# Graph attention on 8 cores: other PSUM banks, a later flush and D masks on VectorE for chunk 14

**Profile.** How to read it: one execution, slowest core, us unless ns; L and a number is a source line. 1 busy time by engine, 2 the same in 40 slices (tenths; PEclk the granted TensorE clock), 3 DMA queues, 4 the chain that set the end, 5 groups by cost and what they waited for, 6 DMA issues and landing times.

```text
span 893.5 us, 24265 instructions; the slowest of 8 cores (884.0 to 893.5 us)
## 1 busy us (share of the span) xinstructions
PE 728.3 (82%) x10782; PEld 677.8 (76%) x10782; DVE 701.3 (78%) x1277; ACT 179.7 (20%) x394; POOL 232.7 (26%) x127
## 2 busy tenths in 40 slices
PE   7987978898887788688788879788887878888893
PEld 2676878798887778687778868787877877777873
DVE  0499859798796888878788796878788687868967
ACT  3678970101010101001020200101020010102025
POOL 0000004333233150604215060521507061330600
PEclk9999999999999999999999999999999999999897
DMA  9979999999999999999999999999999999999900
GB/s 270 341 228 307 339 343 336 325 337 331 338 332 329 337 318 344 339 293 343 337 326 332 326 340 333 334 323 330 343 322 343 337 340 335 334 351 317 327 9 24
DMA packets 44376, 279.11 MB, mean 312 GB/s; under 512 B 5232, under 2 KB 6640, under 8 KB 11760
## 3 DMA queue, kind: packets, MB, share of 16 engines
q1 hardware_dynamic: 43552, 277.43, 92.2%
q10 hardware_dynamic: 720, 0.13, 0.1%
HBM read 277.02 MB, written 0.52 MB: 311 GB/s over the span
## 4 chain that ended last, share of the span: by engine, by line
DVE 34%; PE 29%; DMA 26%; issue 6%; POOL 3%; ACT 2%; DVEq 0%; SPq 0%; ACTq 0%
DMA raw<-adj 25%; PE psum L491 18%; DVE masks L984 15%; PE psum L562 7%; DVE late L1129 5%; POOL late L1315 3%; DVE late L1147 2%; DVE late L1098 2%; PE psum L410 2%; DVE rows L989 1%; DMA own<-xT 1%; DVE y L1016 1%; DVE late L1078 1%; DVE stats L996 1%; PE psum L428 1%
## 5 line engine op out<-in xcount | busy, mean ns | idle before, releaser
L491 PE MATMUL psum<-rows,masks 128*128 128x129 f16 (+1 forms) x8192 | 530.4, 223 | 135.9 <-DVE masks L984 124.6
L491 PEld LDWEIGHTS psum<-rows,masks 128*128 128x128 bf16 x8192 | 498.5, 99 | 156.5 <-DVE masks L984 150.2
L984 DVE TENSOR_SCALAR masks<-raw,wg 128x2048 bf16<-128x2048 int32 (+1 forms) x250 | 339.1, 1368 | 72.0 <-DMA raw<-adj 61.7
L1315 POOL TENSOR_TENSOR late<-own,late 128x512 bf16<-128x512 fp8e4 x112 | 217.5, 1958 | 574.4 <-DVE late L1129 574.4
L562 PE MATMUL psum<-late 128*128 128x129 f16 x1792 | 122.9, 224 | 8.6 <-POOL late L1315 8.6
L562 PEld LDWEIGHTS psum<-late 128*128 128x128 bf16 x1792 | 111.7, 100 | 9.7 <-POOL late L1315 9.6
L1129 DVE SCALAR_TENSOR_TENSOR late<-es_bc,neg_ed,own 128x512 bf16<-128x512 f32 x112 | 108.0, 975 | 8.9 <-PE psum L562 6.6
L717 ACT ACTIVATE staged<-psum 128x258 f32<-128x258 f32 (+1 forms) x30 | 11.4, 385 | 451.9 <-PE psum L491 451.9
L1147 DVE SCALAR_TENSOR_TENSOR late<-late,factors,psum 128x387 f32<-128x387 f32 (+1 forms) x112 | 46.4, 476 | 46.7 <-PE psum L562 46.6
L705 ACT ACTIVATE own<-masks 128x2048 fp8e4<-128x2048 bf16 x32 | 59.9, 1899 | 5.1 <-DVE masks L984 5.1
L1098 DVE SCALAR_TENSOR_TENSOR late<-h,weights,late 128x128 f16<-128x128 f32 x128 | 36.9, 353 | 0.6
(11 more groups left out here) (139 smaller groups left out, 382.0 us busy)
## 6 DMA issues: line engine op xcount, KB each, us to landing
raw<-adj SPq DMA_DIRECT2D x242, 1024.0 KB, 10.2
late<-adj SPq DMA_DIRECT2D x10, 1024.0 KB, 12.0
own<-xT SPq DMA_DIRECT2D x16, 256.0 KB, 8.6
x_in<-x SPq DMA_DIRECT2D x16, 256.0 KB, 11.0
raw<-adj SPq DMA_DIRECT2D x8, 256.0 KB, 5.7
masks<-adj SPq DMA_DIRECT2D x1, 1024.0 KB, 11.8
rows<-adj SPq DMA_DIRECT2D x1, 1024.0 KB, 14.3
out<-masks SPq DMA_DIRECT2D x1, 256.0 KB, 2.3
```

The source lines that it names most:

```text
L491: last = nc.tensor.matmul(psum[:, sum_bank(c, half), pair * DE:pair * DE + width], mask[:, t * CW + i * P:t * CW + (i + 1) * P], rows[:, b ...
L984: nc.vector.tensor_scalar(masks[:, n % MASKS, part], raw_block(n)[:, part], 0.0, mask_w[:, b:b + 1], ALU.is_gt, ALU.mult).then_inc(masks_r ...
L1315: nc.gpsimd.tensor_tensor(mask1(c, s, 1), own[:, half, c * CT + t], mask1(c, s, 0), ALU.subtract).then_inc(mask_d_ready, 1)
```

**Timings so far.**

| | before |
|---|---|
| device time, median of 3 (range) | 896.17 us (896.16 to 896.42) |
| profiled execution, its own time | 895.32 us |
| its span, slowest core (core 3) | 893.5 us |
| spans of the cores | 884.0 to 893.5 us |
| busy: TensorE, VectorE, ScalarE, GpSimd | 728.3, 701.3, 179.7, 232.7 us |
| DMA from HBM, mean over the span | 311 GB/s |
| stretch 836.0 to 846.0: TensorE, VectorE, GpSimd busy | 8.61, 9.73, 6.52 us |
| stretch 846.0 to 857.3: TensorE, VectorE, GpSimd busy | 10.60, 7.02, 0.00 us |
| stretch 857.3 to 893.5: TensorE, VectorE, ScalarE busy | 22.20, 28.04, 17.79 us |

**Task.**

```python
def _L0_gnn_ref(input, adj, M, W, b, a):
    h = jnp.tanh(input @ W + b)
    inp = input @ W
    e = (h @ a)[:, 0]
    mask = (adj[:M] > 0) & valid[None, :]
    scores = jnp.where(mask, e[None, :], neg)
    ...
    return att @ inp          # att: softmax of the masked scores by row

def _L1_gnn_ref(x, adj, W, a):
    h = x @ W
    e = (h @ a[:D, 0])[:, None] + (h @ a[D:, 0])[None, :]
    e = jnp.where(e > 0, e, NEG_SLOPE * e)
    attention = jax.nn.softmax(jnp.where(adj > 0, e, MASK_VAL), axis=1)
    return jax.nn.elu(attention @ h)

x = _layernorm(x + _L0_gnn_ref(x, adj, ...))      # x: 8192 x 128, adj: 8192 x 8192 int32
x = _layernorm(x + _L1_gnn_ref(x, adj, ...))
```

**Patch.** The second half of chunk 14 sums its steps in banks 6, 7 and 2 in place of 3, 4 and 5, and TensorE's start on it waits for the projection of chunk 14, not for the first half's flush. The first half's flush moves from block 250 to block 253; the second half's, from block 254, and `ends_before(0)`, from block 252, move behind the masks of block 255. ScalarE's scaling of the first half moves from block 251 to 254. For chunk 14 alone VectorE makes the D mask too, from the same operands with the opposite comparison, and GpSimd makes none.

```diff
@@ -60,8 +60,8 @@
              (9, 10, 11, 12, 14, 15, 16, 18), (7, 8, 9, 10, 12, 13, 14, 15), (6, 6, 7, 8, 9, 9, 10, 11))
 STEPS_PE = ((16, 17, 18, 19, 25, 26, 27, 28), (14, 15, 17, 18, 20, 22, 23, 25), (11, 12, 14, 15, 17, 19, 20, 21),
             (10, 11, 12, 13, 16, 17, 18, 19), (8, 9, 10, 11, 14, 14, 15, 16), (7, 8, 8, 9, 11, 11, 12, 13))
-FLUSH_VEC = (21, 30), (19, 26), (16, 22), (14, 20), (12, 17), (10, 14)
-BEFORE_SHIFT, BEFORE_SCALE, BEFORE_ADD = 5, (11, 15), 12
+FLUSH_VEC = (21, 30), (19, 26), (16, 22), (14, 20), (12, 17), (10, 14), (13,)
+BEFORE_SHIFT, BEFORE_SCALE = 5, (14, 15)
 
 ALU = mybir.AluOpType
 ACT = mybir.ActivationFunctionType
@@ -109,7 +109,7 @@
 
         found = []
         for c in range(max(n // B - 3, 0), min(n // B, C - 1)):
-            at = times[min(c, len(times) - 1)]
+            at = times[-1] if c == C - 2 else times[min(c, 5)]
             found += [(c, s) for s in range(len(at)) if n == (c + 1) * B + at[s]]
         return found
 
@@ -141,7 +141,9 @@
 
         def step_banks(c, half):
 
-            return SUM_BANKS if c == LAST and half == 1 else STEP_BANKS
+            if half == 1 and c >= LAST - 1:
+                return SUM_BANKS if c == LAST else (BANK_A, BANK_B, SUM_BANKS[2])
+            return STEP_BANKS
 
         def ed_bank(c):
 
@@ -550,6 +552,9 @@
                     pe.wait_ge(y_ready, C)
                     pe.wait_ge(shift1_ready, C)
                     pe.wait_ge(mean_stored, 1)
+                elif c == LAST - 1 and half == 1:
+                    pe.wait_ge(h_stored, c + 1)
+                    pe.wait_ge(shift1_ready, c + 1)
                 elif c + half > 0:
                     pe.wait_ge(flushed, c * OWN + half)
 
@@ -1123,12 +1128,16 @@
                 if c == LAST:
                     dve.wait_ge(masks_ready, ALL_MASKS)
                 elif c == LAST - 1:
-                    dve.wait_ge(mask_d_ready, (LAST - 2) * OWN * CT)
+                    dve.wait_ge(mask_d_ready, (LAST - 1) * OWN * CT)
                 elif k >= 2 * PAIRS:
                     dve.wait_ge(steps_used, k - 2 * PAIRS + 1)
                 nc.vector.scalar_tensor_tensor(out=mask1(c, s, 0), in0=es_bc[:, half],
                                                scalar=neg_ed[:, c % 2, t:t + 1], in1=own[:, half, c * CT + t],
                                                op0=ALU.is_gt, op1=ALU.mult).then_inc(mask_c_ready, 1)
+                if c == LAST - 1:
+                    nc.vector.scalar_tensor_tensor(out=mask1(c, s, 1), in0=es_bc[:, half],
+                                                   scalar=neg_ed[:, c % 2, t:t + 1], in1=own[:, half, c * CT + t],
+                                                   op0=ALU.is_le, op1=ALU.mult).then_inc(mask_d_ready, 1)
 
             def flush(c, half):
 
@@ -1259,13 +1268,13 @@
                 if n == LAST * B + BEFORE_SHIFT:
                     ends_shift(0)
                     x1_before()
-                if n == LAST * B + BEFORE_ADD:
-                    ends_before(0)
                 if n == 4 * B:
                     dve.wait_ge(x1_turned, OWN)
                     steps.did(nc.vector.tensor_scalar(x1_own[:], x1_own[:], -1.0, None, ALU.add))
 
 
+            flush(LAST - 1, 1)
+            ends_before(0)
             norm_last()
             center(LAST)
             ends_before(1)
@@ -1316,7 +1325,8 @@
 
             for n in range(BLOCKS):
                 for c, s in due_steps(n, STEPS_VEC):
-                    mask_d(c, s)
+                    if c < LAST - 1:
+                        mask_d(c, s)
 
 
 # ---- launch: the host turns the nodes' order for each core, cuts the turned adjacency into blocks
```

**After the run.** About level: a run takes 0.41% less time than it did.

The changed kernel took 892.98 us, the kernel before 896.53 us in the same set (medians of 8 runs each). The ratio is 0.9959, 95% interval 0.9945 to 0.9973: faster by 0.41%, 3.6 us, the interval 2.4 to 4.9 us.

A forecast was written before the change was run, and what follows sets the result against it. It took TensorE to bound the kernel from about 829 us to block 255, then an unchanged serial tail. 1.39 + 0.70 - 0.6 = 1.5 us less, from 896.17 to about 894.7 us, range 893.2 to 896.3 us.

The forecast's parts named there:

- the two places of gain: TensorE's idle gaps before blocks 251 (1.39 us) and 255 (0.70 us), which both flushes of chunk 14 leave.
- first term: First half's flush holds VectorE 1.67 us ahead of block 251's mask; moving it wins TensorE's 1.39 us idle time.
- the third: Two D masks before block 247's mask cost 1.4 us against 0.84 us won; TensorE carries along some 0.6 us delay.
- From about 829 us the chain of waits runs almost wholly on TensorE.: To the end of block 255 TensorE sets the time, broken only where it caught up with VectorE's masks twice.
- Second term: Second half's flush holds VectorE 1.66 us ahead of the last block's masks; moving it wins TensorE's 0.70 us idle time.
- The eight D masks cost 5.6 us and get 5.9 us back.: On VectorE, eight masks at about 0.70 us each, against some seven instructions no longer slowed 0.84 us each by GpSimd.
- The slower outcome that was feared: VectorE doesn't get 5.9 us back, falls behind by most of 5.6 us, ending near 899 us; slower had chance 0.07.
- Flush and combination behind the masks don't delay the tail.: After block 255's masks they take about 3 us on VectorE while TensorE needs about 4 us for blocks 254 and 255.

The follow-up runs named there:

- filled kernel before: Kernel before plus nine unused 512-column matmuls on TensorE behind each of blocks 245 and 246; 897.57 us, ratio 1.0000 to the kernel before.

**Why the prediction was right in direction and wrong in size.**

It said 1.5 us less (894.7 us, 893.2 to 896.3 us), most likely within 0.2%. Measured were 3.6 us less (interval 2.4 to 4.9 us), 892.98 us, just outside the range. The direction and the two places of gain were right; one step on who sets the pace was wrong, and with it the size of the first term and, on cores at full clock, the sign of the third. "At full clock" below means cores where block 247 took 2.04 us.

**The main cause is the first flush of chunk 14.** It stood on VectorE between the masks of the blocks 250 and 251, for 1.66 us, and TensorE waited for block 251's mask. With this flush alone put back into the changed kernel, the stretch from block 246's mask to the last normalisation went from 30.88 to 32.76 us on cores at full clock. The whole change moved that stretch from 34.05 to 30.88 us there, so this one move is 1.88 of 3.17 us; the second flush is 0.85 us and the D masks on VectorE are 0.43 us, each measured by taking it back alone.

- *"From about 829 us the chain of waits runs almost wholly on TensorE."* This step failed. The chain is followed on one core, the slowest, core 3; the prediction itself says that another core may have other gaps, but no term allows for it. There the clock was at 1.2 GHz during block 247, TensorE was late, and only 1.39 us of gap was left before block 251. On three of the eight cores of the same execution block 247 ran at full clock in 2.04 us, the gap was 2.54 us, and block 251 started almost at the same point, 19.96 us after block 246's mask began (core 3: 20.09 us). With matmuls added that kept the clock up, the kernel before took the same (ratio 1.0000) and the same 34.05 us on four cores. Up to block 251 VectorE set the pace; the slow matmuls only filled part of a wait. At full clock the three terms measured 1.88 + 0.85 + 0.43 = 3.16 us, where the prediction has 1.39 + 0.70 - 0.6 = 1.5 us.
- *First term, 1.39 us for the gap before block 251.* Mis-sized for this reason: the gap was 2.54 us on cores at full clock, and the flush's move alone was worth 1.88 us there. On cores with a slow block 247 it was worth about 1.6 us (33.50 to 33.71 us with this flush alone put back, 31.89 to 32.09 us without). After the change TensorE sets the pace from block 247 on, so the clock counts: 30.9 us where block 247 runs at full clock, 31.9 to 32.1 us where it doesn't. The gain is 3.2 us on the first and about 2.2 us on the second, 2.8 us in the mean of eight cores. Part of that mean is the chance that five of the eight cores after and only three before had the fast block 247; at equal shares it is about 2.6 us, an estimate.
- *Second term, 0.70 us for the gap before block 255.* Right, but a gap costs more than its idle time: with the second flush alone put back the stretch grew by 0.85 us, the gap of 0.70 us and 0.15 us more.
- *Third term, 0.6 us lost because block 247's mask ends later "and the delay is carried along by TensorE".* It was the furthest off. Block 247 did start 0.48 us later, but at full clock the delay was not carried along: it was over by block 251, since VectorE set the pace there and reached the first flush 0.44 us earlier without GpSimd beside it. The D masks on VectorE gained 0.43 us at full clock, with the flushes moved or not. Only on cores with a slow block 247 did they cost something, 0.1 to 0.4 us.
- *The eight D masks cost 5.6 us and get 5.9 us back.* Right as a balance: made on VectorE they took 0.66 us each from start to start, 5.3 us, and no block mask was slowed any more. Its surplus is what the sum left out. With the D masks alone moved the kernel took 896.28 us against 897.87 us (ratio 0.9989, 0.9960 to 1.0017), and the stretch changed by -0.43 us at full clock. The slower outcome that was feared, VectorE falling behind by most of 5.6 us, did not come.
- *Flush and combination behind the masks don't delay the tail.* Right on the slowest core of the changed kernel, where flush and combination end before TensorE does. With little to spare: where the last tiles arrived 0.55 us late, on another core, the stretch was 31.15 us against 30.88 us, and where they arrived 1.47 us late, in a run with added matmuls, 32.24 us against 30.88 us.

Not taken back alone were the move of the combination and the other banks; the three parts leave 0.01 us for them. Open is the distance between 2.8 us in the traces and 3.6 us of device time. The interval of the latter holds both. A gap before block 251 can also bring the clock down, as three cores of the filled kernel before show (block 251 in 3.39 to 3.57 us, the stretch 1.4 to 1.5 us longer), and a kernel without the gap can't lose time in that way; that this happens in timed runs of the kernel before is only argued, none of its eight profiled cores shows it.

**What to carry to other kernels.**

When a gap is to be priced by the idle time in front of an instruction, look at the same gap on all cores: if it changes while the waited-for instruction starts at the same time, the other engine sets the pace, and the gap of a core where the idle engine is late understates what can be won: here 1.39 us on that core, 1.88 us measured at full clock. What relieves the engine that sets the pace then counts too, though it is not the engine that the chain of waits names. Between two masks that a busy engine waits for, put no work whose result nobody needs yet; where it waits for free PSUM banks only, other banks buy the right to do it later. Put one part of a change back at a time and read one stretch that begins where the programs are still alike: here parts of 0.4 to 1.9 us agreed between cores to some hundredths there, and could not be told apart in device times.

**What the runs showed of the hardware.**

The granted clock fell to 1.2 GHz around block 246 on every core of the kernels before and after, and stayed there for about 3.4 us on some cores and 6.8 us on others (about 10.2 us on one core of each of two kernels tried). With matmuls in the idle time it did not fall there on any core. In the kernel before the low stretch was short on three cores and in the changed one on five, though both programs are alike up to there. Core 3 before and core 3 after, windows (columns of the first: us, TensorE busy, granted clock, DMA share, GB/s; the second has the busy time of weight loads, VectorE, ScalarE and GpSimd behind TensorE's):

```profile
824.00:826.00 2.00, 1.59 (x23) 0.87 1.03 340
826.00:828.00 2.00, 1.19 (x11) 0.50 1.05 352
828.00:830.00 2.00, 1.17 (x12) 0.50 0.95 291
830.00:832.00 2.00, 2.00 (x21) 0.50 1.05 356
832.00:834.00 2.00, 2.00 (x35) 0.92 0.96 340
```

```profile
822.00:824.00 2.00, 0.90 (x9) 0.90 (x10) 2.00 (x5) 0.00 (x0) 0.00 (x0) 0.72 1.04 385
824.00:826.00 2.00, 2.00 (x21) 2.00 (x19) 2.00 (x4) 0.00 (x0) 0.00 (x0) 0.50 1.01 348
826.00:828.00 2.00, 0.60 (x8) 0.42 (x6) 2.00 (x4) 0.00 (x0) 0.00 (x0) 0.93 0.97 315
```

The lower level is the half of full speed, 0.50, and ahead of the fall TensorE had idled 2.42 us on both. The Trainium skill, "TensorE: Matmul & The Clock Gate", section "What's actually happening", says that the monitor behind this clock does not start with the kernel, so that the same kernel gets a different number of slow matmuls from one run to the next; these traces agree in that the cores of one execution, with the same program, had slow matmuls for different lengths of time. What they add is that it need cost next to nothing: 34.05 us with the short fall, 34.17 to 34.27 us with the long one, as long as another engine sets the pace. In the changed kernel, where TensorE does, the same difference cost about 1.1 us (30.87 to 31.15 us against 31.89 to 32.09 us).
